# Edge stage: the one-hots for the packed source rows are made by ScalarE in two passes instead of VectorE compares

### What is the reference?

```python
past, future = edge_index[0], edge_index[1]
x_past, x_future = x[past], x[future]
fwd_in = concat([x_future, x_past, edge_attr], axis=1)      # 32 + 32 + 16
flow_fwd = relu(relu(fwd_in @ W1f + b1f) @ W2f + b2f)
fwd_agg = segment_sum(flow_fwd, future, N)
bwd_in = concat([x_past, x_future, edge_attr], axis=1)
flow_bwd = relu(relu(bwd_in @ W1b + b1b) @ W2b + b2b)
bwd_agg = segment_sum(flow_bwd, past, N)
```

### What does the change do?

VectorE's two `is_equal` compares a chunk go. ScalarE makes each half of `unpack` from the same `slot_at` in two passes: `Square(2 * slot_at + bias)`, with a bias of minus twice the slot number of the partition, which gives 0 where they agree and 4 or more elsewhere, and `Relu(1 - that)`, which gives 1 or 0. The second pass waits for the first by a semaphore. VectorE made the one-hots one chunk ahead, ScalarE makes them two chunks ahead: one half between `y_split_hi` and the hidden layer's Relu, the other between `y_split_mid` and `take_sums`. The one-hots of chunks 0 and 1 are made ahead of the loop, before the first `y_split_hi`.

```diff
-                        def unpack_hots(c, h, j):
-
-                            hold(dve, slot_in[h], 16 * (j + 1))
-                            hold(dve, turned, c - 1)
-                            for a in range(CW):
-                                ins = v.tensor_scalar(unpack[h][:, a, :], slot_at[h][:, :], slot_of[:, a:a + 1], None,
-                                                      ALU.is_equal)
-                            ins.then_inc(unpack_ready, 1)
-
...
-                        unpack_hots(0, 0, 0)
...
-                            if ahead:
-                                unpack_hots(c + 1, 1 - h, j + h)
...
+                        def unpack_hot(c, h, j, a):
+
+                            if a == 0:
+                                hold(act, slot_in[h], 16 * (j + 1))
+                                hold(act, turned, c - 1)
+                                hold(act, unpack_ready, c)
+                            nc.scalar.activation(slot_off[a][:, :], slot_at[h][:, :], ACT.Square, bias=slot_of[:, a:a + 1],
+                                                 scale=2.0).then_inc(slot_off_ready, 1)
+                            hold(act, slot_off_ready, c * CW + a + 1)
+                            ins = nc.scalar.activation(unpack[h][:, a, :], slot_off[a][:, :], ACT.Relu, bias=unit[:, 0:1],
+                                                       scale=-1.0)
+                            if a == CW - 1:
+                                ins.then_inc(unpack_ready, 1)
+
...
                             if ahead2:
                                 y_split_hi(c + 2, h, j + 1)
+                                unpack_hot(c + 2, h, j + 1, 0)
...
                             if ahead2:
                                 y_split_mid(c + 2)
+                                unpack_hot(c + 2, h, j + 1, 1)
...
                         square0(0)
+                        for h in range(2):
+                            for a in range(CW):
+                                unpack_hot(h, h, 0, a)
                         y_split_hi(0, 0, 0)
```

More of the change, by code:

```diff
@@ L198, in gnn @@
         inactive = sb("inactive", [P, TILES])
-        eps0 = sb("eps0", [P, 1])
+        eps0, unit = sb("eps0", [P, 1]), sb("unit", [P, 1])
         SRC, DST = 0, 1
@@ L462, in _ @@
                         v.memset(eps0[:, :], EPS / 1.5625)
+                        v.memset(unit[:, :], 1.0)
                         v.memset(one[:, :], 1.0)
@@ L1615, in edges_fast @@
                 s_rest, s_parts = buf("s_rest", [P, CW, D]), [buf(f"s_part{i}", [P, CW, D], BF16) for i in range(3)]
-                slot_of = buf("slot_of", [P, CW])
+                slot_of, slot_off = buf("slot_of", [P, CW]), pair("slot_off", [P, CE], BF16)
                 r0, z0, sq0 = pair("r0", [P, U, D]), buf("z0", [P, U, D]), buf("sq0", [P, U, D])
@@ L1632, in edges_fast @@
                     "z0_ready", "sq0_ready", "var0_ready", "rs0_ready", "y0_ready", "source_chain"))
-                unpack_ready, s_hi_ready, s_rest_ready, s_mid_ready, s_lo_ready, rows_cleared = (sem(f"h_{n}") for n in (
-                    "unpack_ready", "s_hi_ready", "s_rest_ready", "s_mid_ready", "s_lo_ready", "rows_cleared"))
+                slot_off_ready, unpack_ready, s_hi_ready, s_rest_ready, s_mid_ready, s_lo_ready, rows_cleared = (sem(f"h_{n}") for n in (
+                    "slot_off_ready", "unpack_ready", "s_hi_ready", "s_rest_ready", "s_mid_ready", "s_lo_ready", "rows_cleared"))
                 (put_ready, same_ready, pick_ready, picked, placed, turned, turned_out, hid_mm, hid_ready,
@@ L1715, in _ @@
                         setup = Chain(dve, set_up, 11)
+                        for j in range(CW):
+                            v.tensor_scalar(slot_of[:, j:j + 1], trash[:, :], -2.0, float(2 * N - 2 * j * P), ALU.mult, ALU.add)
                         setup.step(v.tensor_scalar(rank[:, :], trash[:, :], float(-N), None, ALU.add))
                         v.tensor_scalar(rank[:, :], rank[:, :], -1.1, 70.0, ALU.mult, ALU.add).then_inc(rank_ready, 1)
-                        for j in range(CW):
-                            v.tensor_scalar(slot_of[:, j:j + 1], trash[:, :], float(j * P - N), None, ALU.add)
                         for m in range(WB):
```

### What did one profiled run look like?

One profiled execution on the slowest core, in us unless ns is written; L12 is line 12 of the kernel. 1 busy time (PEld: TensorE's weight loads), 2 busy tenths in 40 slices (PEclk: granted clock), 3 DMA queues, 4 the chain that ended last, 5 costly groups with the idle time before them and its releaser, 6 DMA issues. The chain is left out here.

```text
span 2622.7 us, 61835 instructions
## 1 busy us (share of the span) xinstructions
PE 1750.3 (67%) x18555; PEld 1200.2 (46%) x18555; DVE 2052.1 (78%) x6323; ACT 1213.1 (46%) x2923; POOL 1752.3 (67%) x1492
## 2 busy tenths in 40 slices
PE   0233447764666555555488798888888888848886
PEld 0222336653433333333256555555555555536664
DVE  3976988873666577777789888888889888828887
ACT  0867137762444344455444444444444444426664
POOL 5877427776777675554178888888888888853331
PEclk9999997765666555555589988888988888869998
DMA  1034204443898822222355555555555555537775
GB/s 41 14 92 110 71 26 139 122 130 95 204 209 202 198 68 82 82 83 86 103 97 99 97 97 91 95 97 93 91 98 96 90 93 96 87 80 198 193 192 127
DMA packets 550465, 286.06 MB, mean 109 GB/s; under 512 B 351728, under 2 KB 468312, under 8 KB 550336
## 3 DMA queue, kind: packets, MB, share of 16 engines
q1 hardware_dynamic: 351484, 236.05, 32.6%
q0 software_dynamic: 87808, 22.57, 11.9%
q10 hardware_dynamic: 111044, 26.04, 5.1%
HBM read 180.97 MB, written 103.48 MB: 108 GB/s over the span
## 5 line engine op out<-in xcount | busy, mean ns | idle before, releaser
L881 PE MATMUL bank<-spread,lanes 128*128 128x128 f32 (+1 forms) x1568 | 543.4, 508 | 352.4 <-ACT lanes L1040 171.8
L1704 POOL DMA_INDIRECT backward<-h_sums,h_put_src x392 | 635.4, 1621 | 138.6 <-issue 82.6
L881 PEld LDWEIGHTS bank<-spread,lanes 128*128 128x128 f32 x1568 | 364.0, 292 | 531.2 <-ACT lanes L1040 335.0
L422 POOL DMA_INDIRECT ring<-in_x_dram,src_get x392 | 405.1, 1034 | 213.1 <-issue 187.3
L739 DVE TENSOR_TENSOR node_sums<-node_sums,bank 128x128 f32 (+1 forms) x784 | 276.7, 353 | 158.9 <-PE bank L881 68.9
L439 POOL DMA_INDIRECT late<-means,get_c x196 | 194.7, 993 | 140.3 <-DVE spread L721 75.3
L1694 POOL DMA_INDIRECT h_y_src<-y_rows,get_c x196 | 210.8, 1076 | 105.3 <-issue 105.3
L1040 ACT ACTIVATE lanes<-off,one 128x256 f32<-128x256 f32 (+1 forms) x294 | 159.7, 543 | 255.4 <-PE bank L881 250.4
L439 POOL DMA_INDIRECT ring<-means,get_c x196 | 204.0, 1041 | 72.5 <-issue 59.5
L1966 PE MATMUL bank<-h_unpack,h_s_part 128*32 128x512 bf16 x588 | 207.1, 508 | 0.0
L1579 PE MATMUL bank<-h_hi,h_hot 128*128 128x32 bf16 x1568 | 131.0, 179 | 51.6 <-DVE node_sums L1587 51.4
(11 more groups left out here) (296 smaller groups left out, 5099.6 us busy)
## 6 DMA issues: line engine op xcount, KB each, us to landing
means<-node_sums SPq DMA_DIRECT2D x98, 256.0 KB, 2.4
backward<-zeros SPq DMA_DIRECT2D x98, 256.0 KB
h_y_win<-y_lanes SPq DMA_DIRECT2D x392, 64.0 KB
h_rows<-src_padded SPq DMA_DIRECT2D x98, 256.0 KB
node_sums<-lane_dram SPq DMA_DIRECT2D x49, 256.0 KB
x_in<-means SPq DMA_DIRECT2D x49, 256.0 KB
y_rows<-y_out SPq DMA_DIRECT2D x49, 256.0 KB, 2.2
y_lanes<-y_out SPq DMA_DIRECT2D x49, 256.0 KB, 2.9
```

The costliest lines, as they stand in the source:

```text
L422: pool.indirect_dma_start(ring[n % RING][:, u, :], None, x, bass.IndirectOffsetOnAxis(get[SRC][:, n, u:u + 1].bitcast(U32), 0)).then_inc(g ...
L881: ins = nc.tensor.matmul(bank[h][:, u * w:(u + 1) * w], lanes[h][:, u, :], spread[h][:, u * w:(u + 1) * w], start=True, stop=True)
L1704: pool.indirect_dma_start(backward[u // 2], bass.IndirectOffsetOnAxis(ix_put[m % 2][:, u:u + 1].bitcast(U32), 0), sums[m % 2][:, u, 0:D], ...
```

### What were the times without the change?

| | before |
|---|---|
| median of three runs | 2626.62 us |
| the profiled execution's own time | 2625.21 us |
| its span in the profile | 2622.7 us |
| mean granted TensorE clock | 0.794 |
| VectorE busy, whole span | 2052.1 us (78%) |
| GpSimd busy, whole span | 1752.3 us (67%) |
| ScalarE busy, whole span | 1213.1 us (46%) |
| stretch 1600 to 1800 us (edge stage): VectorE / GpSimd / ScalarE / TensorE busy of 200 us | 178.45 / 165.05 / 82.45 / 170.89 |

### What was predicted before the run?

The prediction took GpSimd to bound the edge stage at an unchanged 10.4 us period. It summed 2626.6 us before, plus 9.5 for the late start, minus 3 for shorter scatters, to 2633 us, range 2624 to 2643.

### Did it help?

New time over old: 1.0381, so slower.

| | before | after |
|---|---|---|
| median | 2627.63 us (4 runs) | 2727.9 us (4 runs, 2724.32 to 2733.73) |
| ratio, 95% interval | | 1.0381 [1.0351, 1.0411] |
| profiled execution: time, span | 2625.21, 2622.7 us | 2727.72, 2725.6 us |
| first and last scatter of the edge stage begin at | 1314.70, 2325.5 us | 1326.43, 2431.9 us |

The change made the kernel 100 us slower, and the profiled spans differ by 102.9 us. That splits in three by the scatters: the first begins 11.7 us later, from the first to the last takes 1105.5 us instead of 1010.8 (+94.7), and the rest, behind the last one, is 3.5 us shorter. So nine tenths of the loss is the pace of the loop, not its start.

The account below looks back on a forecast made before the run.

Parts of the forecast that it names:

- the late start: Start of the edge stage: the first split begins 9 to 10 us late, delaying the first scatter; about +9.5 us.
- GpSimd sets the pace of the edge stage: Edge stage, 1400 to 2200 us: GpSimd's scatters, gathers and gaps fill 802.6 us, so relieving VectorE only lengthens its wait.
- The four passes take about 2.4 us and fit into ScalarE's 2.4 us of waiting: ScalarE, each chunk: the added passes just fit into its wait before copying the sums, so the period stays 10.4 us.
- A pass costs as much as a cast of that size: ScalarE's passes over 128x512 elements: 0.62 us each, about 2.4 us for four with a short wait inside each pair.
- The first scatter comes 9.5 us late: Edge stage start: ScalarE waits for chunk 1's slots, landing about 1294.4, before its first split; about +9.5 us.
- GpSimd's scatters get 3 us shorter in all without the compares: Edge stage scatters: if compares partly cause the 1.623 us mean against 1.55 shortest, up to 0.06 us a chunk returns.
- the rival: Edge stage: VectorE's compares stretch GpSimd's instructions 0.15 us a chunk, 15 us in all, giving 2621 us; faster 0.08.

### Why was the prediction wrong?

**Main cause.** The measured loss of 100 us comes from where the new work stands and when its input lands, not from how much it is. ScalarE's first pair of passes, with its wait for the slot numbers, stands ahead of the hidden layer's Relu and of the middle split of the source rows, the cast for which VectorE waits. That closes a loop: VectorE's same-id compare, SyncE's loads with the slots behind the windows, their landing, the first pair, the Relu, the middle split, VectorE's low split, the next same-id compare. In the trace one turn takes 11.6 us, and GpSimd's turn takes 10.4. With the first pair moved behind the middle split and nothing else touched, the kernel took 2639.3 us instead of 2727.9 (before the change 2627.2); with the slots issued one chunk sooner, 2650.6; with the first pair left out, 2636.1; with the second pair left out, which is as much work but behind the split, 2730.6.

That the forecast was slower came out, but its reason, the late start, made up 11.7 of the 102.9 us by which the profiled executions differ.

Point by point:

- **GpSimd sets the pace of the edge stage, so freeing VectorE gives nothing: right for the kernel before, and for the change once the loop is broken.** With the first pair behind the middle split and the first one-hots made later, the kernel still took 2631.3 us, 1.0019 [1.0009, 1.0029] of before, and VectorE waited 0.97 us a chunk for the sums, where it had waited 0.54 (41.8 us for 77 chunks).
- **The four passes take about 2.4 us and fit into ScalarE's 2.4 us of waiting, so the period stays at 10.4 us: this is the step that failed.** It took a sum of idle time as a budget, wherever the work goes. The idle time lay ahead of the copy of the sums, at the end of ScalarE's turn; the first pair went ahead of instructions that others wait for. And it put the wait for the slots in the loop at nothing, without a reason; but their use had moved from about 9 us behind their issue to the moment of landing. ScalarE waited 0.86 us a chunk for them, VectorE 1.57 us for ScalarE, and the period became 11.43 us: 94.7 us more between the first and the last scatter.
- **A pass costs as much as a cast of that size, 0.62 us: undersized, and four of them were summed too low.** Four times 0.62 us is 2.48 us, without a wait. A pass took 0.72 us, and a pair 1.4 us, as the second pass begins 0.75 us after the first. This was not the cause: with all four passes kept and the first pair behind the middle split, the period was 10.4 us again, and the first to the last scatter took only 3.2 us more than before.
- **The first scatter comes 9.5 us late, because ScalarE waits for the slots of the first two chunks ahead of the first high split: nearly right in size and right in mechanism.** It came 11.7 us late, 11.2 if counted from the stage's first gather. With the first pair moved behind the middle split it came 8.8 us late and the loss was 12.1 us; with the one-hots of chunks 0 and 1 made at later places as well, 2.6 us late and a loss of 5.1, though the intervals of these two overlap.
- **GpSimd's scatters get 3 us shorter in all without the compares: wrong.** The mean scatter took 1625 ns against 1623, and 1630 with the first pair moved and the first one-hots made later. In the kernel before, 18 scatters between 1400 and 2200 us began while those compares ran; they took 1.61 us in the mean, no more than the others. So the rival, that the compares stretch GpSimd's work by 15 us in all, falls with it.

On the landing: the Trainium skill's page "DMA: Bandwidth & Descriptors", section "Rules for kernel authors", advises to issue a DMA early and to wait on its semaphore late, so that the fixed cost overlaps. The trace agrees: issued at the same place in SyncE's order, the slots cost no wait while they were used about 9 us later, and 0.86 us a chunk once they were used as they landed.

On the price of a pass: the Trainium skill's page "ScalarE: Activation LUTs", section "What ACT_TABLE_LOAD costs", gives (N + 335) / 1.2 ns for an activation with a bias per partition, an estimate of 706 ns for 512 columns, and says that such an operand adds about 93 ns. The trace agrees: the passes, which have one, took 705 to 724 ns, the casts without one about 617.

### What carries over to other kernels?

An engine's idle time is no budget by itself: ask at which instruction it idles, and put new work there, behind everything that another engine waits for. When the use of a loaded tile moves to an earlier place, read how long before that place its DMA is issued; a load that nobody waited for can become the wait that closes a loop through the engine that issues it. A loop through three engines shows in no busy share: follow one turn of it in the timeline and hold its length against the turn of the engine that set the pace.

### What did the runs show of the hardware that was not expected?

With the slots issued one chunk sooner, GpSimd's accumulating scatters had a longer tail: 32 of 302 took over 1.9 us between 1400 and 2200 us, up to 2.6, where the kernel before had 7 of 307, up to 2.4; the shortest stayed at 1.55 us. At 47 ns in the mean of about 300 scatters that is some 14 us of this stretch, and most of what that kernel still lost in its loop (1026.6 us from the first to the last scatter, 15.8 more than before).

The two traces tie this tail to VectorE. Each of the 39 long scatters began while VectorE ran the same-id compare (28 times; it takes 1.22 us) or a split of the windows (11 times), and each ended 1.42 to 1.50 us after that instruction. With the slots sooner 47 scatters began during the same-id compare and took 1.96 us in the mean, and before the change 3; the mean of all the others is 1.62 us in both kernels. So the scatters differ by where in GpSimd's order the compare falls. That GpSimd is held until VectorE has finished is read from these times; no run moved the compare alone.
